# Four exponent slots, and attention values handled for four key blocks in every second visit

### What does this kernel compute?

```python
xn = layernorm(x)                                   # x: 16 x 2048 x 1024
q = xn @ q_w.T + q_b                                # 16 heads of 64
xd = depthwise_conv(xn, conv_w, stride=2) + conv_b  # 1024 positions
k, v = xd @ k_w.T + k_b, xd @ v_w.T + v_b
s = softmax(q @ k.T / 8) @ v @ out_w.T + out_b
h = gelu(einsum('nd,edh->neh', xn, w1) + b1)        # 8 experts, hidden 2048
ffn = ((einsum('neh,ehd->ned', h, w2) + b2) * norm_g).sum(experts)
out = x + s * silu(ffn)
```

### Which lines change?

The exponents go round four slots, two in `X` and two in the memory of `og` read as bf16. The values of two visits' key blocks (four blocks, eight matmuls) are issued together in visits 4, 8, 12 and, in chunks of two jobs, after group 15; visits 2, 6, 10 and 14 hold scores alone. ScalarE's waits for free slots reach four key blocks back instead of two, and two waits guard the space of `og`.

```diff
+        ogb = og.bitcast(BF16)
+        XS = [X[:, 0, :], X[:, 1, :], ogb[:, 0, :], ogb[:, 1, :]]
...
     (values)
                         e.matmul(pv[0:64, :], vp[:, kc + d, pr * 128:pr * 128 + 64],
-                                 X[:, d, 0:512], start=st, stop=sp_)
+                                 XS[2 * (bt % 2) + d][:, 0:512], start=st, stop=sp_)
...
     (TensorE, second phase)
                             bt = b0 + i // 2
-                            if b0 < bt <= b1_:
+                            if b0 < bt <= b1_ and (bt - b0) % 2 == 0:
+                                values(bt - 2)
                                 values(bt - 1)
                             if bt < b1_:
                                 scores(bt)
...
                 if nj == 2:
+                    values(b1_ - 2)
                     values(b1_ - 1)
...
     (ScalarE, exponents)
-                    if k >= 2:
-                        e.wait_ge(s_av, k - 1)
-                        e.wait_ge(s_sum, 9 * n + max(1, kc - 2) if kc >= 2 else 9 * n - 3 + kc)
+                    if k >= 4:
+                        e.wait_ge(s_av, k - 3)
+                        e.wait_ge(s_sum, 9 * n + max(1, kc - 4) if kc >= 4 else 9 * n - 5 + kc)
+                    if c == 0 and k == k0 + 2:
+                        for s in range(2):
+                            e.wait_ge(s_st[s], 16 * 8 * p)
...
-                    e.activation(out=X[:, k % 2, :], in_=SL[k % 2], func=AF.Exp,
+                    e.activation(out=XS[k % 4], in_=SL[k % 2], func=AF.Exp,
...
     (VectorE, sums)
-                        e.tensor_tensor(out=acc[:, :], in0=acc[:, :], in1=X[:, d, :],
+                        e.tensor_tensor(out=acc[:, :], in0=acc[:, :], in1=XS[(kc + d) % 4],
...
     (VectorE, chunk 15)
                     if c == 15 and i >= 8:
+                        if i == 8:
+                            e.wait_ge(s_av, 8 * JB[gc])
                         final(p * 16 + i - 8)
```

More of the change, by code:

```diff
@@ L558, in values @@
                         e.matmul(pv[0:64, :], vp[:, kc + d, pr * 128:pr * 128 + 64],
-                                 X[:, d, 0:512], start=st, stop=sp_)
+                                 XS[2 * (bt % 2) + d][:, 0:512], start=st, stop=sp_)
                         e.matmul(pv[64:128, :], vp[:, kc + d, pr * 128 + 64:pr * 128 + 128],
-                                 X[:, d, 512:1024], start=st, stop=sp_).then_inc(s_av, 1)
+                                 XS[2 * (bt % 2) + d][:, 512:1024], start=st, stop=sp_).then_inc(s_av, 1)
                 def ring_free(r):
@@ L884, in sums @@
                         e.wait_ge(s_sum, 9 * n)
-                    e.tensor_tensor(out=acc[:, :], in0=X[:, 0, :], in1=X[:, 1, :],
+                    e.tensor_tensor(out=acc[:, :], in0=XS[0], in1=XS[1],
                                     op=ALU.add).then_inc(s_sum, 1)
```

### What did one profiled run look like?

The page is one execution under the profiler, slowest core; times in us unless marked ns, Lnnn a source line. Parts: engine busy times, 40 slices in busy tenths (PEclk is TensorE's granted clock), DMA queues, the critical chain, the costliest instruction groups (busy, mean ns, idle before and its releaser), DMA issues.

```text
span 4359.0 us, 59984 instructions; the slowest of 8 cores (4346.4 to 4359.0 us)
## 1 busy us (share of the span) xinstructions
PE 4268.0 (98%) x20754; PEld 1827.2 (42%) x20754; DVE 1657.9 (38%) x2200; ACT 1608.9 (37%) x2152; POOL 456.3 (10%) x868
## 2 busy tenths in 40 slices
PE   7999999999999999999999999999999999999998
PEld 3444444444444444444444434344444444444443
DVE  4343443332534423323444353532435323323334
ACT  2324444333244433333322244443333333333332
POOL 2110101001011011011011101011010110011010
PEclk9999999999999999999999999999999999999999
DMA  9554444445654344344485434344345443344343
GB/s 174 89 89 60 71 60 72 67 63 81 129 97 88 62 71 71 61 71 73 93 155 99 84 58 73 56 66 76 65 87 127 65 77 66 63 71 75 63 71 97
DMA packets 146478, 352.71 MB, mean 81 GB/s; under 512 B 17416, under 2 KB 17544, under 8 KB 144656
## 3 DMA queue, kind: packets, MB, share of 16 engines
q0 software_dynamic: 121856, 297.92, 42.9%
q1 hardware_dynamic: 23472, 50.87, 3.7%
q10 hardware_dynamic: 864, 0.09, 0.0%
HBM read 629.90 MB, written 16.78 MB: 148 GB/s over the span
## 4 chain that ended last, share of the span: by engine, by line
PE 88%; issue 5%; DVE 4%; DMA 2%; DVEq 0%; POOL 0%; ACT 0%; SPq 0%; POOLq 0%; ACTq 0%
PE pA L482 39%; PE pB L594 35%; PE pA L526 3%; PE pV L558 3%; PE pS L542 2%; DVE acc L891 2%; DMA ows<-ow 1%; PE pS L452 1%; PE pA L542 1%; PE pV L452 1%; DVE y L945 1%; PE pB L576 1%; DVE hl L898 1%; PE pS L422 1%; PE pS L428 1%
## 5 line engine op out<-in xcount | busy, mean ns | idle before, releaser
L594 PE MATMUL pB<-W,h 128*128 128x512 bf16 x8192 | 1854.0, 379 | 3.5 <-DVE y L941 2.2
L482 PE MATMUL pA<-xn,W 128*128 128x512 bf16 x8192 | 1798.7, 379 | 3.6 <-ACT xn L654 2.9
L945 DVE TENSOR_TENSOR y<-pB,y 128x512 f32<-128x512 f32 x960 | 658.2, 689 | 2250.0 <-PE pB L594 2249.5
L688 ACT ACTIVATE h<-pA,b1s 128x512 bf16<-128x512 f32 x1024 | 705.7, 689 | 1462.9 <-PE pA L482 1462.9
L594 PEld LDWEIGHTS pB<-W,h 128*128 128x128 bf16 x8192 | 769.9, 98 | 1034.9 <-issue 166.3
L482 PEld LDWEIGHTS pA<-xn,W 128*128 128x128 bf16 x8192 | 782.1, 98 | 944.1 <-issue 16.6
L891 DVE TENSOR_TENSOR acc<-acc,X 128x1024 f32<-128x1024 f32 x384 | 468.7, 1221 | 20.6 <-DVE acc L891 0.9
L730 ACT ACTIVATE X<-pS 128x1024 bf16<-128x1024 f32 x256 | 261.9, 1023 | 556.0 <-PE pS L544 535.4
L293 POOL DMA_DIRECT2D W<-w x512 | 271.5, 530 | 1560.7 <-PE pA L482 1519.4
L299 POOL DMA_DIRECT2D W<-w x256 | 135.3, 533 | 2132.9 <-PE pB L594 2132.5
L730 ACT ACTIVATE X<-pA 128x1024 bf16<-128x1024 f32 x256 | 261.1, 1020 | 0.0
(11 more groups left out here) (116 smaller groups left out, 1573.7 us busy)
## 6 DMA issues: line engine op xcount, KB each, us to landing
W<-w POOLq DMA_DIRECT2D x512, 256.0 KB, 4.2
W<-w POOLq DMA_DIRECT2D x256, 512.0 KB, 7.1
xt<-x SPq DMA_DIRECT2D x64, 256.0 KB, 4.0
out<-og SPq DMA_DIRECT2D x64, 256.0 KB, 2.7
xt<-x SPq DMA_DIRECT2D x24, 512.0 KB, 4.7
qws<-qw POOLq DMA_DIRECT2D x32, 256.0 KB, 4.3
ows<-ow POOLq DMA_DIRECT2D x7, 1024.0 KB, 11.5
y<-x SPq DMA_DIRECT2D x8, 512.0 KB, 11.4
```

The costliest lines, as they stand in the source:

```text
L482: mm = e.matmul(A[i % 2], W1[:, u, cc, :], xn[half][:, cc, ts * 512:(ts + 1) * 512], start=(cc == 0), stop=(cc == 7))
L594: mm = e.matmul(B[r % 2], h[:, u, t * 128:(t + 1) * 128], W2[:, dh, u, :], start=(u == 0), stop=(u == 7))
L688: e.activation(out=h[:, u, ts * 512:(ts + 1) * 512], in_=A[i % 2], func=AF.Gelu, bias=b1[:, uh * 8 + u, e_i:e_i + 1]).then_inc(s_h, 1)
L945: e.tensor_tensor(out=y[:, dh, t, :], in0=B[RG[gc, i] % 2], in1=y[:, dh, t, :], op=ALU.add).then_inc(s_y, 1)
```

### How long did it take before?

| | before |
|---|---|
| median time, us (3 runs: 4362.9 to 4365.2) | 4365.15 |
| profiled execution: its time, us | 4360.94 |
| its span on the slowest core, us | 4359.0 |
| spans of the 8 cores, us | 4346.4 to 4359.0 |
| TensorE clock granted | 0.997 to 0.999 |
| TensorE busy | 4268.0 us, 98% |
| VectorE, ScalarE busy | 38%, 37% |
| chain of work that ended last | TensorE 88%, issue 5%, VectorE 4%, DMA 2% |

### What was expected?

TensorE, busy for 98% of the span, was taken to bound the kernel. One-job chunks were to gain 36 x 0.62 = 22 us and two-job chunks 14 x 0.4 = 6, together 28: 4337 us, range 4327 to 4352.

### What happened to the run time?

Faster: a run takes 0.56% less time than it did.

| | before | after |
|---|---|---|
| median time, us | 4365.15 | 4336.18 |
| ratio to before, with its 95% interval | | 0.9944 (0.9922 to 0.9966) |
| profiled execution, us | 4360.94 | 4333.55 |
| its span on the slowest core, us | 4359.0 | 4331.7 |

A forecast was written before the change was run, and what follows sets the result against it.

The forecast's parts named there:

- A batch fewer saves 0.55 us, two pairs more in the next cost 0.48, 0.07 us net: On TensorE, each of the 128 dissolved values batches saves 0.55 us and adds about 0.48 to the next, 9 us altogether.
- The wait ahead of the denominators hides what visit 8 gains, so a one-job chunk gains 0.62 us: One-job chunks: 0.07 us from visits 2 and 4, 0.55 from visit 6, visit 8's 0.48 hidden; 36 chunks give 22 us.
- A two-job chunk gains 0.4 us: Allowance of 0.4 us for each of 14 two-job chunks, 6 us, with skipping at visit 10 worth nothing and visit 12 growing.
- The new wait at group 11 behind the short visit 10: Two-job chunks: with visit 10 shortened, TensorE should wait for VectorE to take out group 10; no size given for the wait.
- Neither the exponents nor the stores from `og` bring a new wait: Exponents keep their time or get more, and stores from `og` land before a pass's third exponent; no new wait expected.
- The way to the other side: Groups 8, 11, 12 find ring tiles held, longer visits 4, 12 lie bare: 4382 us; chance of slower 0.04.
- the 0.9 us a chunk: Loss supposed in each of 50 chunks, over the 28 us gained, if the way to the other side held: 4382 us.
- Faster by 28 us: Whole kernel: 22 us from one-job chunks plus 6 us from two-job chunks; chance 0.89 of faster by over 0.2%.

### Why was the prediction right, and where two of its terms were off?

A weight chunk's second phase has 16 groups of 8 matmuls, numbered from 0, and in 50 of the 64 chunks it also holds one or two attention jobs, with a visit for attention after each even group; VectorE takes every group out of a ring of two PSUM tiles, which the denominators (after group 10) share. The values are the attention matmuls that read the exponents; a merge is one batch of them in place of two.

The main cause of the measured outcome: in every chunk that holds attention, the values of visit 6 moved from in front of a chain of VectorE's to inside it, where TensorE would have waited. VectorE's chain from the sums after group 7 to the denominators lasts 5.93 us in both kernels and begins 2.68 us after group 7's first matmul in both; TensorE's values within it grew from 0.55 to 0.98 us, and TensorE's wait at its end fell from 0.75 to 0.30 us in one-job chunks and from 0.34 us to nothing in two-job chunks. By place, as sums on core 7 in us:

| stretch of the chunk | before | after | late pair merged alone |
|---|---|---|---|
| first scores to the scores of visit 4 (50 chunks) | 465.1 | 459.0 | 465.1 |
| from there past visits 6 and 8, to group 11 (36 one-job chunks) | 518.4 | 502.8 | 502.8 |
| the same, to the denominators (14 two-job chunks) | 193.4 | 187.7 | 187.8 |
| denominators to the scores of visit 12 (14 two-job chunks) | 80.0 | 83.9 | 78.9 |
| scores of visit 12 to the end (14 two-job chunks) | 109.4 | 104.3 | 104.3 |
| group 11 to the end (36 one-job chunks) | 311.1 | 310.7 | 310.7 |

The stretch around visits 6 and 8 gave 21 of the 29 us. A merge saves 0.12 us by itself, as at visits 2 and 4, where nothing waits; in 50 chunks that is 6 of these 21 us, and about 15 are the wait's. So about half of the kernel's gain comes from work that fills this wait, its largest single part; the rest is the merges' own saving at visits 4 and 8 (12 us) and at the end of two-job chunks (5 us), less 4 us lost around visits 10 and 12.

With only the late pair of batches of each job merged the kernel took 4338.9 us (ratio 0.9931), nearly all the gain; with only the early pair merged, as many batches dissolved, the ratio was 0.9990 with 1 inside its interval; with the four slots alone 0.9991, also with 1 inside. With the wait taken away by denominators two groups later, the same change gained 0.24 us in an ordinary one-job chunk instead of 0.57 on average; a wait of 0.46 us at group 13 was then there in both kernels, behind all values. No run took the wait away in the two-job chunks, so their share of about 4 us is read from the trace alone.

- *A batch fewer saves 0.55 us, two pairs more in the next cost 0.48, 0.07 us net.* The saving was right, the cost a little high: the distance of scores from scores around a short visit fell by 0.56 us (4.65 to 4.09) and around a long one rose by 0.44 (to 5.09), so a merge is worth 0.12 us. The later pairs start 0.22 us apart, not 0.24. That term was taken from the one distance that a batch of two pairs shows, the first after a change of matmul kind. Each change in the kind of matmul costs about 0.09 us here (0.31 instead of 0.22). The Trainium skill, "TensorEngine Tiling (Array Packing)", Key Properties, says that changing the tiling mode drains the engine. The trace agrees in that every such change costs these 0.09 us more.
- *The wait ahead of the denominators hides what visit 8 gains, so a one-job chunk gains 0.62 us.* Right in mechanism, a little too large in size: 0.53 us in an undisturbed chunk (32.30 to 31.77). The step that was missed: group 11 waits for VectorE to take out group 10. Before, the 0.75 us wait had covered that; after, the denominators start earlier against it and 0.15 us comes back (0.56 to 0.71 us from the denominators to group 11). With the merge worth 0.12 instead of 0.07, the sum is 0.12 + 0.56 - 0.15 = 0.53.
- *A two-job chunk gains 0.4 us.* Too small: 0.57 us, and 8.6 us over the 14 chunks where 6 had been forecast. The 0.4 had been set and not added up. The new wait at group 11 behind the short visit 10 came as forecast (0.30 us). What had been overpriced is the merge at the end of such a chunk: its last batch stood apart in the kernel before, and its second pair started 0.32 us after the first. The end of a two-job chunk before, and after:

```profile
383.94 1.02 ACT L730 ACTIVATE X<-pA 128x1024 bf16<-128x1024 f32 x1
...
384.79 0.40 PE L558 MATMUL pV<-X,vp 128*64 128x512 bf16 x1
...
385.11 0.38 PE L558 MATMUL pV<-X,vp 128*64 128x512 bf16 x1
...
385.64 10.74 PE L482 MATMUL pA<-xn,W 128*128 128x512 bf16 x49
```

```profile
383.05 0.40 PE L560 MATMUL pV<-X,vp 128*64 128x512 bf16 x1
...
383.72 0.38 PE L560 MATMUL pV<-og,vp 128*64 128x512 bf16 x1
...
384.04 2.33 PE L484 MATMUL pA<-xn,W 128*128 128x512 bf16 x10
```

  Twice the values take 0.99 us after (383.05 to 384.04) and 0.85 before (384.79 to 385.64). In 10 of the 14 chunks the old batch took 0.76 us, so with the 0.56 us of the dropped batch this merge gains 0.33 us and not 0.07. The exponent that the second pair reads ended at 384.96 (383.94 and 1.02 more), after the first pair had started, and the pair came at 385.11; that fits its 0.32 us, but no run took it apart.
- *Neither the exponents nor the stores from `og` bring a new wait.* Held: TensorE's waits after name no exponent, and with the slots and guards alone the time did not move beyond its interval.
- *The way to the other side: groups behind a shorter visit find their ring tile still held.* In part it came: group 8 waits 0.14 us behind visit 6, which the wait hides in one-job chunks, and in two-job chunks the stretch around visits 10 and 12 became 0.27 us longer. It never came near the 0.9 us a chunk that had been put beside it.
- *Faster by 28 us.* Measured 29.0, by 20.4 us in the one-job chunks (22 forecast) and 8.6 in the two-job chunks (6 forecast). The two misses are of opposite sign, so that the total is closer than its terms is luck.

The early merge is not worth having in two-job chunks: merged late only, such a chunk took 35.80 us, against 36.04 with both merges. Merging late only in the two-job chunks, and keeping both merges in the one-job chunks, should give 14 x 0.24 = 3.4 us more; that is an estimate from these two medians, and no run shows it.

### What carries over to other kernels?

When one engine is busy 98% of the time, look at where its few short waits stand in a repeating pattern (here 48 times 0.67 us), and at what starts the chain that it waits for. Work that can be deferred should be moved from before the start of that chain to inside it; here that gave about 0.4 us a chunk. The same merge ahead of the chain gave 0.12 us, one behind it cost 0.27 us, and more buffers without moved work gave nothing. Then check the waits that the removed one had covered: a second wait on the same ring gave back 0.15 us of each 0.56, and set the floor that later denominators ran into as well.

### What did the runs show of the hardware?

Pairs of matmuls that use half of the array's columns each start 0.24 us apart behind a change of kind and 0.21 to 0.22 us apart from the second distance on (1030.43, 1030.67, 1030.88, 1031.10), so a batch of two pairs overstates what a further pair costs. Exponents written to and read from the space of a float32 tile cost the same as those in `X`: 1,022 ns on ScalarE for scores read from `pS` and 1,017 ns for those from `pA`, and 1,220 ns for VectorE's sums, in either place.
